# Row sums shared out anew between TensorE and GpSimd, and the order of work at both ends

## The diff under test

The row sums are shared by tile and no longer by pairs of tiles. For c > 0 the exponentials of j = 0 go to the ring, and GpSimd's first addition reads tiles 0 and 1 from the ring and writes `acc`; for c = 0 tile 0 still lies in `acc`. In every pass but the last, GpSimd also adds tile j = 2 of the blocks c = 2 and c = 3. In the last pass tiles 7 and 11 of block 3 go to TensorE. The first input comes in four transfers with a semaphore each; the weights' absolute sum is formed behind the low parts of x, and TensorE starts the first product before these are there. The exponential's table is loaded by a small activation in the last chunk of the first stage. In the last stage the numerators of the second batch entry are asked for ahead of the store of a chunk instead of behind it. In its last chunk TensorE finishes each piece of 128 rows before it starts the next.

```diff
--- before.py
+++ after.py
@@ -95,14 +95,34 @@
     return sum(on_diagonal(i) for i in range(s))
-def summed(gr, last):
-    c, j = GROUPS[gr]
-    return not (last and c > 0 and j >= CT * c)
-def summed_before(gr, last):
-    return sum(summed(g, last) for g in range(gr))
+EXTRA = [(2, 2), (3, 2)]
+def by_gpsimd(s, last):
+    c, j = STEPS[s]
+    if last and c > 0 and (on_diagonal(s) or (c, j) in [(3, 7), (3, 11)]):
+        return False
+    return j % 2 == 1 or not last and (c, j) in EXTRA
+def by_tensor(s, last):
+    return STEPS[s][1] > 0 and not by_gpsimd(s, last)
+def added_before(s, last):
+    return sum(by_gpsimd(i, last) for i in range(s))
+NADD = added_before(NSTEP, False)
+def added_with(s):
+    c, j = STEPS[s]
+    return s + 1 if c > 0 and j == 0 else s
@@ -376,6 +396,7 @@
         const_a = sem("const_a")
         bias_in = sem("bias_in")
         xt_in = sem("xt_in")
+        xt_first = [sem(f"xt_first{j}") for j in range(CT)]
         xt_used = sem("xt_used")
         w_in = [sem(f"w_in{i}") for i in range(4)]
         whi_done = sem("whi_done")
@@ -528,8 +549,7 @@
         def weights(s, h):
-            c, j = STEPS[s]
-            return Pb[s % RING][:, h, :] if j else acc[c % 2][h // 2][:, h % 2, :]
+            return Pb[s % RING][:, h, :] if s else acc[0][h // 2][:, h % 2, :]
         def tail(body):
@@ -563,7 +583,8 @@
         @block.sync
         def _(sp):
-            sp.dma_start(xt[:], x_v[0]).then_inc(xt_in, 16)
+            for j in range(CT):
+                sp.dma_start(xt[:, j], x_v[0][:, j]).then_inc(xt_first[j], 16)
             sp.dma_start(w_stage[1][:], w_q).then_inc(w_in[1], 16)
             sp.dma_start(w_stage[0][:], w_f).then_inc(w_in[0], 16)
             for s in credited:
@@ -797,13 +818,16 @@
             def chunk(n, b, c):
                 if n == 1:
                     spread(1)
+                if n + NX < NCHUNK:
+                    sp.wait_ge(al_done, START + (n + 1) * KT)
+                    load_numerators(1, c)
                 parts = [slice(j, j + 1) for j in range(CT)] if n + 1 == NCHUNK else [slice(0, CT)]
                 for part in parts:
                     sp.wait_ge(oo_done, START + n * CT + part.stop)
                     sp.dma_start(out_v[n][:, part], oo[c % 2][:, part]).then_inc(oo_out[c % 2], 16)
                 if n + NX < NCHUNK:
-                    load_numerators(1, c)
                     load_xg(n + NX)
             tail(chunk)
@@ -864,15 +888,19 @@
                     o = (j - CT * c) * P
                     for p in range(NPAIR):
                         pool.wait_ge(exp_done, START + exps + s * HQ + 2 * p + 2).then_inc(pool_waited, 1)
-                        tile = (Pb[s % RING][:, 2 * p:2 * p + 2] if j else acc[c % 2][p])[:, :, o:o + P]
+                        tile = (Pb[s % RING][:, 2 * p:2 * p + 2] if s else acc[0][p])[:, :, o:o + P]
                         g.affine_select(out=tile, in_=tile, compare_op=ALU.is_ge, fill=0.0, base=0,
                                         pattern=[[0, 2], [1, P]], channel_multiplier=-1).then_inc(sel_done, 1)
-                def add(gr):
-                    c, j = GROUPS[gr]
-                    s = 2 * gr + 1
-                    o = max(0, j + 1 - CT * c) * P
-                    if j == 0:
+                def add(s):
+                    c, j = STEPS[s]
+                    o = max(0, j - CT * c) * P
+                    fresh = c > 0 and j == 1
+                    if fresh:
+                        pool.wait_ge(L_full, START + qn * NCH + c - 1)
+                    elif j == 1:
                         pool.wait_ge(pv_done, START + qn * NSTEP + s)
                     for p in range(NPAIR):
                         heads, to = slice(2 * p, 2 * p + 2), acc[c % 2][p]
@@ -880,9 +908,10 @@
                             pool.wait_ge(sel_done, START + (qn * NDIAG + diagonals_before(s)) * NPAIR + p + 1).then_inc(pool_waited, 1)
                         else:
                             pool.wait_ge(exp_done, START + exps + s * HQ + 2 * p + 2)
-                        if j > 0:
-                            pool.wait_ge(sum_done, START + (qn * NG + summed_before(gr, not more)) * NPAIR + p - 1)
-                        g.tensor_tensor(to[:, :, o:], to[:, :, o:], Pb[s % RING][:, heads, o:], ALU.add).then_inc(sum_done, 1)
+                        if j > 1:
+                            pool.wait_ge(sum_done, START + (qn * NADD + added_before(s, not more)) * NPAIR + p - 1)
+                        one = Pb[(s - 1) % RING][:, heads] if fresh else to[:, :, o:]
+                        g.tensor_tensor(to[:, :, o:], one, Pb[s % RING][:, heads, o:], ALU.add).then_inc(sum_done, 1)
                 def later_keys(qn, c):
                     i, k = c % 2, qn * NCH + c
@@ -908,11 +937,13 @@
                         select(s)
                         select(s + 1)
-                        if j > CT * c and summed(gr, not more):
-                            add(gr - 1)
-                            add(gr)
+                        if j > CT * c and by_gpsimd(s + 1, not more):
+                            add(s - 1)
+                            add(s + 1)
                     else:
-                        add(gr)
+                        for tile in (s, s + 1):
+                            if by_gpsimd(tile, not more):
+                                add(tile)
                     for masked in masked_keys(qn, gr):
                         later_keys(*masked)
                     if gr in DIVIDED_AT:
@@ -984,6 +1015,9 @@
                     act.wait_ge(gs_out[j % 2], START + (n * (CT // 2) + j // 2) * 16)
                     a.activation(gs[j % 2][:], zb[j % 2][:], ACT.Silu).then_inc(gs_done, 1)
                     max_rows(early_share(n, early_slot("gate", j)))
+                if n == NCHUNK - 1:
+                    a.activation(rstd[:, 0:1], zeros[:, 0:1], ACT.Exp)
                 for k in range(KT):
                     high(NQ + k)
                     max_rows(early_share(n, early_slot("keys", k)))
@@ -1002,14 +1036,18 @@
             def exps(qn, s, last=False):
                 c, j = STEPS[s]
                 o = max(0, j - CT * c) * P
-                if j == 0:
-                    act.wait_ge(L_full, START + qn * NCH + c - 1)
+                if s == 0:
+                    act.wait_ge(L_full, START + qn * NCH - 1)
                 else:
                     act.wait_ge(pv_done, START + qn * NSTEP + s - RING + 1)
-                    if s % 2:
-                        act.wait_ge(sum_done, START + (qn * NG + summed_before(max(0, s // 2 - 1), last) - (s < 2)) * NPAIR)
+                    if s > RING:
+                        taken = added_with(s - RING)
+                        if by_gpsimd(taken, last):
+                            act.wait_ge(sum_done, START + (qn * NADD + added_before(taken + 1, last)) * NPAIR)
+                    elif s < RING and qn > 0 and by_gpsimd(NSTEP + s - RING, False):
+                        act.wait_ge(sum_done, START + ((qn - 1) * NADD + added_before(NSTEP + s - RING + 1, False)) * NPAIR)
                 for h in range(HQ):
                     act.wait_ge(S_full, (qn * NSTEP + s) * HQ + h + 1)
                     a.activation(weights(s, h)[:, o:], score_bank(s * HQ + h, last)[:, o:], ACT.Exp, scale=SCALE).then_inc(exp_done, 1)
@@ -1055,8 +1093,11 @@
             def moments(n):
                 own = n * 2 * CT
-                dve.wait_ge(xt_in, (n + 1) * 16)
+                if n:
+                    dve.wait_ge(xt_in, n * 16)
                 for j in range(CT):
+                    if n == 0:
+                        dve.wait_ge(xt_first[j], 16)
                     v.bn_stats(stats[:, j, :], xt[:, j, :]).then_inc(ln_own, 1)
                 dve.wait_ge(ln_own, own + CT).then_inc(dve_waited, 1)
                 for j in range(CT):
@@ -1089,10 +1130,10 @@
             moments(0)
             normal(0)
+            for k in range(KT):
+                x_low(0, k)
             dve.wait_ge(w_in[0], 16)
             v.tensor_reduce(wabs[:], w_stage[0][:], AX.XY, ALU.add, apply_absolute_value=True).then_inc(wabs_done, 1)
-            for k in range(KT):
-                x_low(0, k)
             for k in range(KT):
                 y_low(0, k)
             dve.wait_ge(wtot_done, 1)
@@ -1293,9 +1334,6 @@
             for k in range(KT):
                 turn_x(0, k)
-            pe.wait_ge(wabs_done, 1)
-            t.matmul(psW[:, 0:1], ones[:], wabs[:], start=True, stop=True).then_inc(wtot_done, 1)
             def max_scores(entries):
                 for n in entries:
@@ -1339,6 +1377,9 @@
                     for a, (left, right) in enumerate(parts):
                         if n == 0 and weights is not None and a != 1:
                             pe.wait_ge((whi_done, None, wlo_done)[a], weights + 1)
+                        if n == 0 and weights == 0 and bank == 0 and a < 2:
+                            pe.wait_ge((xh_done, xl_done)[a], KT)
```

(34 more changed lines are left out.)

## The computation

```python
def reference(x, Wq, Wk, Wv, Wo, weight, bias, ln_gamma, ln_beta):
    # x is 2 x 2048 x 512 float32; all weights are 512 x 512
    xn = _layernorm(x)
    q, k, v = xn @ Wq, xn @ Wk, xn @ Wv          # 16 heads of 32
    scores = jnp.einsum('bthd,bshd->bhts', q, k)
    scores = scores * tril(ones)                  # masked scores are 0, not -inf
    attn = jax.nn.softmax(scores / T ** 0.5, axis=-1)
    s = jnp.einsum('bhts,bshd->bthd', attn, v).reshape(B, T, 512) @ Wo
    w_q = clip(round(weight / (mean(abs(weight)) + 1e-5)), -1, 1)
    g = silu(layernorm(xn, ln_gamma, ln_beta) @ w_q.T + bias)
    return x + s * g
```

## Where the time went without the edit

| | |
|---|---|
| measured time, median of 3 | 1534.5 us (1533.64 to 1537.15) |
| profiled execution, its own time | 1533.04 us |
| its span | 1531.3 us |
| TensorE busy | 1484.9 us, 97% |
| VectorE busy | 1045.5 us, 68% |
| ScalarE busy | 773.8 us, 51% |
| GpSimd busy | 865.7 us, 57% |

### Its profile

How to read it: one execution, slowest core, us unless ns; L and a number is a source line. 1 busy time by engine, 2 the same in 40 slices (tenths; PEclk the granted TensorE clock), 3 DMA queues, 4 the chain that set the end, 5 groups by cost and what they waited for, 6 DMA issues and landing times. The chain is left out here.

```text
span 1531.3 us, 24566 instructions
## 1 busy us (share of the span) xinstructions
PE 1484.9 (97%) x8554; PEld 899.1 (59%) x8554; DVE 1045.5 (68%) x2413; ACT 773.8 (51%) x1614; POOL 865.7 (57%) x723
## 2 busy tenths in 40 slices
PE   5999999999999999999999999999999999999898
PEld 4788888888544455555554545545455554543586
DVE  7546666544787777777777777777777777773367
ACT  4333322332545656656566566656666666667211
POOL 4100000000566878778887787877878778777501
PEclk9999999999899999999999999999999999999999
DMA  6568965548824514242450542424155161124588
GB/s 208 180 183 233 262 188 164 165 142 216 227 49 113 123 39 104 85 105 53 116 118 23 140 110 50 106 86 105 42 124 113 30 139 51 51 83 138 187 300 307
DMA packets 118348, 201.26 MB, mean 131 GB/s; under 512 B 23216, under 2 KB 40752, under 8 KB 117200
## 3 DMA queue, kind: packets, MB, share of 16 engines
q1 hardware_dynamic: 118224, 199.69, 47.5%
HBM read 123.02 MB, written 76.09 MB: 130 GB/s over the span
## 5 line engine op out<-in xcount | busy, mean ns | idle before, releaser
L885 POOL TENSOR_TENSOR acc<-acc,Pb 128x1024 f32<-128x1024 f32 (+2 forms) x308 | 598.9, 1974 | 150.8 <-PE psO L1444 128.0
L1015 ACT ACTIVATE Pb<-psS 128x512 f32<-128x512 f32 (+2 forms) x1122 | 518.4, 532 | 302.0 <-PE psS L1421 291.7
L1132 DVE TENSOR_REDUCE mx<-psM 128x1 f32<-128x512 f32 x768 | 484.5, 683 | 148.8 <-PE psM L1321 147.6
L1421 PE MATMUL psS<-half 97*128 97x512 f32 (+1 forms) x1247 | 475.0, 398 | 12.3 <-ACT Pb L1015 8.9
L1321 PE MATMUL psM<-half 96*128 96x512 f32 (+3 forms) x1280 | 457.6, 383 | 8.0 <-DVE mx L1129 3.1
L1421 PEld LDWEIGHTS psS<-half 97*128 97x128 f32 x1247 | 234.3, 190 | 252.3 <-issue 104.9
L1321 PEld LDWEIGHTS psM<-half 96*128 96x128 f32 x1280 | 235.3, 190 | 79.3 <-DVE mx L1132 28.7
L1129 DVE CUSTOM_DVE_ANT_0 psM<-psM,negm 128x256 f32<-128x256 f32 (+3 forms) x512 | 238.3, 518 | 56.7 <-PE psM L1321 56.1
L1444 PE MATMUL psO<-Pb,Vs 128*32 128x512 f32 (+3 forms) x2304 | 266.9, 534 | 2.2 <-POOL Pb L868 2.2
L1149 DVE TENSOR_TENSOR st_lo<-psP,st_hi 128x512 fp32r<-128x512 f32 x64 | 43.9, 688 | 118.7 <-ACT st_hi L977 118.7
L1450 PE MATMUL psL<-Pb,ones 128*32 128x512 f32 (+3 forms) x1072 | 124.8, 535 | 0.0
(11 more groups left out here) (103 smaller groups left out, 1478.2 us busy)
## 6 DMA issues: line engine op xcount, KB each, us to landing
half<-q_hi SPq DMA_DIRECT2D x32, 512.0 KB, 9.8
half<-k_hi SPq DMA_DIRECT2D x32, 512.0 KB, 9.7
xt<-in_L_attn_x SPq DMA_DIRECT2D x8, 1024.0 KB, 8.2
q_hi<-st_hi SPq DMA_DIRECT2D x32, 256.0 KB, 4.5
q_lo<-st_lo SPq DMA_DIRECT2D x32, 256.0 KB, 4.8
gate<-gs SPq DMA_DIRECT2D x32, 256.0 KB, 2.2
k_hi<-st_hi SPq DMA_DIRECT2D x32, 256.0 KB, 2.8
k_lo<-st_lo SPq DMA_DIRECT2D x32, 256.0 KB, 2.9
```

The lines of the kernel that those rows point to most:

```text
L885: g.tensor_tensor(to[:, :, o:], to[:, :, o:], Pb[s % RING][:, heads, o:], ALU.add).then_inc(sum_done, 1)
L1015: a.activation(weights(s, h)[:, o:], score_bank(s * HQ + h, last)[:, o:], ACT.Exp, scale=SCALE).then_inc(exp_done, 1)
L1132: ins = v.tensor_reduce(flat[:, heads, slots], bank[:, 0:ns * w].rearrange("p (a b c) -> p a b c", a=nh, c=w), AX.X, ALU.max)
L1421: t.matmul(score_bank(n, last)[:, o:], Ks[par][j // HALF][0:MROW + 1, h, j % HALF * P:(j % HALF + 1) * P], Qs[par][c // 2][0:MROW + 1, h, ...
```

## On the chip

The edit saved 1.6% of the run time.

The changed kernel took 1510.38 us (median of 4, 1508.16 to 1516.87) beside 1535.83 us for the kernel before; the ratio is 0.9842, 95% interval 0.9809 to 0.9876. Timed again, beside new executions of the kernel before, it took 1513.11 us beside 1534.18 us, ratio 0.9853 (0.9834 to 0.9873).

What follows compares the result with a forecast made beforehand. The prediction took TensorE, busy about 128.5 of every 130 us in the attention, as the bound. Its terms, 10.3 - 1.0 + 2.3 + 1.0 + 2.6 + 0.5 = 15.7 us, gave 1518.8 us; range 1512 to 1527.

Steps and rivals of the forecast that it cites:

- The main cause: Last pass: TensorE sums two tiles more (24 for 22), charged at 0.86 us each against the 14 tiles taken away.
- Summing fewer tiles on TensorE: Attention, first seven passes: 14 tiles go to GpSimd at 0.86 us of TensorE each; 12 net, 10.3 us won.
- new waits: Attention: three GpSimd adds in a row (about 12 us) might raise ScalarE's 7.7 us of waits; 1 us given back.
- GpSimd's freed wait: Attention: GpSimd's 128.0 us waiting on TensorE's use of the first tile goes, except in first query blocks; counted as room.
- The feared collapse: Starts of 14 long blocks: ring stays full, some 3 us waited in each, 42 us against 16 won, 1560 us; slower 0.05.
- GpSimd's price: Attention: each tile moved to GpSimd costs it 2 x 1.97 us, with GpSimd busy about 105 of 130 us.
- The start: Kernel start: 2.47 us of statistics overlap the input's arrival and the first product's 1.46 us idle goes; 2.3 us won.
- The table of the exponential: Ahead of the attention: loading the exponential's table early wins 1 us.
- The end: Last stage: requesting the last attention values ahead of one store wins 2.6 us, finishing pieces singly some 0.5 us.
- Asking for the last attention values ahead of the store: Last stage: GpSimd waits for these values, 29.45 us in the chain; requesting them ahead of one store wins 2.6 us.
- Finishing the pieces of 128 rows singly: Last chunk: three pieces' vector work moves under TensorE, whose sixteen low matmuls then end last; some 0.5 us won.

## Review

### Why the forecast had the right sign and too small a gain

**The main cause was booked with the wrong sign.** In the last pass two tiles more are summed by TensorE, and the forecast charged them as 1.7 us of TensorE's time, two times 0.86 us. That step failed. Block 3 of the last pass became 9.47 us shorter (47.55 to 38.08 us). With these two tiles handed over as the only edit of the kernel before, the block took 39.33 us, and the kernel 1528.15 us for 1537.55 us. With them given back to GpSimd in the changed kernel, the block took 45.40 us, and the kernel 1521.9 us. TensorE was not what bounded that block: GpSimd came to the additions of tiles 9 and 11 so late that ScalarE waited 4.47 us for room in the ring (the four buffers of exponentials) and TensorE 3.21 us for ScalarE, then 2.21 us for the masking queued behind the additions. After TensorE had been busy for 4.31 of 8 us, its granted clock stood at 0.50, the lower of its levels of 1.2 and 2.4 GHz, for 6.7 us, while it stayed at 1.00 in the changed kernel's block. TensorE idled 6.50 us of that block before and nothing after, and its own work there fell from 41.05 to 38.08 us in spite of the two tiles more. The Trainium skill, page "TensorE: Matmul & The Clock Gate", section "What's actually happening", has 1.2 GHz as the array's clock when it has been idle and 2.4 GHz when it has been busy, and the trace agrees: eight records took 2.28 us at the lower level, for 1.06 us. The profile before had the evidence: 4.5 us of ScalarE's 7.7 us of waits for GpSimd were one single wait. It was read as a total and not looked up in its place.

**Summing fewer tiles on TensorE: right, and smaller than booked.** Fourteen tiles of the first seven passes at 0.86 us were to give 12.0 us, less 1 us given back to new waits. Without these tiles the changed kernel's blocks 2 and 3 took 7.9 us more. Block 2 gave 0.82 us a pass, nearly the full price. Block 3 gave 0.3 us a pass. In the third pass TensorE there waited 0.5 us for VectorE's row maxima, a wait that it had not before; over the whole kernel its waits for that one reduction rose from 1.6 to 4.4 us. What took the rest of block 3's share stays open.

**GpSimd's freed wait was named and given no price.** The forecast had it that the wait for the first tile's value product, 128.0 us in all, would go for all blocks of a pass but the first, and used this only as room for the extra work. Something beside the moved tiles was worth time of its own: block 1, to which no tile was moved, became 4.15 us shorter over seven passes, 0.6 to 1.0 us in each of the last six, and kept that when the extra tiles were taken away. GpSimd starts the additions at the end of that block 1.4 us sooner, and a wait of ScalarE, and through it one of 0.6 us of TensorE, is gone. That the start is earlier because the wait for the value product went is argued from the timelines; it was not tried by itself.

**The feared collapse did not come.** Had the ring stayed full at the start of each long block, 1560 us were to be expected. ScalarE's waits for GpSimd fell from 7.7 to 1.9 us, with GpSimd busy for 113.7 us of the third pass's 126.7. GpSimd's price was read too low, though: 1.97 us is a mean over three widths, and an addition of full width took 2.39 us before and 2.40 us after, so a tile costs it 4.8 us and not 3.9.

**The start gave 0.2 us in the profiled pair, for 2.3 booked.** The first input now comes in four pieces. The statistics did overlap their arrival and the first product began 1.88 us sooner, still behind an idle time of 0.77 us. But its first eight matmuls took 2.05 and 1.86 us by fours, for 1.19 and 1.09 us before, and at the end of the first stage 0.22 us were left. In a second profile of the same kernel the first four took 1.17 us. There the gate's transposes began 2.0 us sooner than before, yet at the end of the first stage nothing was left (386.66 us against 386.61 us): on the way TensorE waited 1.6 us for VectorE's low parts, for 0.6 us before, and 0.8 us for a transfer. ScalarE's last copy of the first stage starts at 384.8 to 386.0 us in six profiles with the new start, and at 386.0 and 387.1 us in two with the old one. So the term is worth somewhere between nothing and about 1 us; it was not tried alone.

**The table of the exponential: right.** 1 us was booked. ScalarE's load of the exponential's table, 1.28 us, left the way to the first exponentials, and with the start's 0.22 us the first value product came 1.55 us sooner.

**The end gave nothing, for 3.1 us booked as gain.** In the profiled pair the last stage got 1.5 us longer (95.97 to 97.49 us). That size is uncertain: with the code of the kernel before in this stage another profile took 99.4 us, and with the new code four took 96.69 to 99.20 us. Both steps booked missed what VectorE would do. Asking for the last attention values ahead of the store brought them 2.6 us sooner, as booked, but the store went out later, and VectorE waited 13.3 us and not 9.2 us for its output buffer. It then came late to the low parts of the last chunk. Finishing the pieces of 128 rows singly needs those low parts after eight matmuls instead of 32, so TensorE idled 3.5 us and ran its next matmuls at 0.63 us for 0.39 us, with the granted clock at 0.50 for 3.4 us. With the pieces finished together again the stage took 95.48 us, against 97.49 and 97.05 us; with the request behind the store again, 96.67 us.

Up to the end of the first block the pair differs by 2.34 us. Of that, 0.2 us are the start's and 1.3 us the table's. The rest may be the clock's, which stood at its lower level at the start of the attention for 10.2 us in both profiles with the old code, and for 3.4 or 6.8 us in the six others. Whether the change did that was not tried.

Adding up the profiled pair: 9.5 us from the last block, 7.9 us from the moved tiles, 4.3 us for block 1 and small rests, 2.3 us up to the end of the first block, less 1.5 us at the end, is 22.5 us.

### What to carry to other kernels

Before pricing work that moves onto the busiest engine, find the single longest waits and see where they stand: a block in which another engine's queue holds a ring is bounded by that queue, and relieving it can gain many times what the moved work costs (here 9.4 us against 1.7 us). The last pass deserves its own reading, since it has no row maxima of a next pass to make, and a gap can cost again in the clock (here 6.5 us of waits and 3.0 us of slower work). Bringing a transfer forward pays only if the engine that uses the data isn't held by what was pushed back.

### What the runs showed of the hardware that was not expected

VectorE's two-input subtractions are slow beside GpSimd's additions. Four VectorE subtractions for the low parts took 8.46 us beside GpSimd's additions, and 2.49 us without them, in the changed kernel:

```profile
1394.68 8.46 DVE L1258 TENSOR_TENSOR al<-ac,ah 128x512 fp32r<-128x512 f32 x4 [11.35 <-ACT ah L1061]
```

```profile
1491.30 2.49 DVE L1258 TENSOR_TENSOR al<-ac,ah 128x512 fp32r<-128x512 f32 x4
```

The Trainium skill, page "SBUF — State Buffer", section "Who interferes with whom", has it that a VectorE instruction with two inputs in SBUF contends with a GpSimd instruction that reads SBUF, and the trace agrees. The last block had such subtractions in it before too (6.78 us for four), beside a GpSimd that was already late.

For GpSimd it made no difference where the operands of an addition lay. At the same width, 128x1024, an addition that reads both from the ring takes 2382 ns, and one that also reads `acc` 2401 ns:

```profile
L914 POOL TENSOR_TENSOR acc<-acc,Pb 128x1024 f32<-128x1024 f32 x168 | 398.4, 2401 | 32.2 <-ACT Pb L1053 31.8
```

TensorE's clock fell behind short waits too. With the two tiles alone handed over, TensorE waited 0.84 and 0.95 us for ScalarE in the last chunk, and the granted clock went to 0.50 for 6.8 us. The kernel before waited 0.95 and 0.96 us at the same place, and its clock stayed at 1.00. The same code can so take 95.97 us or 99.4 us for the last stage.

The first matmuls of a kernel ran at about half pace in one execution and at full pace in the next, 2.05 us or 1.17 us for the same four. The view gives a granted clock of 1.00 over 12 to 20 us in both, but the trace's records of the clock begin only at 19.57 us in the first and at 15.53 us in the second, so the 1.00 ahead of them was not recorded. In all eight profiles the pace changes where the records begin. Single matmuls of this width took 0.63 us ahead of them and 0.39 us behind, just as they did in the last chunk at granted clocks of 0.50 and 1.00. That reads as a start at the lower level, though no record says so.
